# A graph-attention layer on one Trainium2 core: POOL cleans one of the four pieces of each chunk of the adjacency matrix

## The chip, the core and the metric

The kernel runs on one core of a Trainium2 chip. A core has TensorE (PE in the profile, PEld for its weight loads), VectorE (DVE), ScalarE (ACT), GpSimd (POOL) and SyncE (SP), each with its own list of instructions, which wait for each other by semaphores. The metric is the device time of one execution in microseconds; less is better.

## What is computed

One attention layer over a graph of 8192 items and 8192 entities with 64 features each, then a residual sum and a layer normalisation:

```python
def _L0_gnn_ref(item_embs, entity_embs, adj, W, a):
    Wh = item_embs @ W
    We = entity_embs @ W
    scores = (Wh @ a1)[:, None] + (We @ a2)[None, :]
    e = jnp.where(scores > 0, scores, ALPHA * scores)
    e = jnp.where(adj > 0, e, NEG_BIG)
    attention = jax.nn.softmax(e, axis=1)
    entity_emb_weighted = attention @ entity_embs
    h_prime = entity_emb_weighted + item_embs
    return jax.nn.elu(h_prime)

x = _layernorm(x + _L0_gnn_ref(x, entity_embs, adj, W, a), axis=-1)
```

`adj` is an int32 matrix of 8192 x 8192 zeros and ones (256 MB), of which about one in a thousand is set.

## The kernel before

Rows of items are worked in 16 superblocks of 512 (NS = 16, four blocks of 128 rows, NB = 4). The columns of the matrix are taken in four chunks of 2048 (NC = 4, chunk 0 to 3) and, for the products, in 64 tiles of 128 (NT = 64). The loop over tiles of one superblock is called a period here; it is function `period(s)`, written once for each engine.

*Marks.* POOL's queue loads the matrix and turns it from int32 to bf16 on the way (L279, `load_columns`): one chunk comes in two halves of 1024 columns (h = 0, 1), each with its own semaphore `adj_loaded`, into one of six buffers `marks0` to `marks5`. A chunk then holds zeros and ones. *Cleaning* (VectorE's `clean`, L535) makes of them, in place, (value <= 0) + 2^-40, a number near one where no edge stands and a tiny one where an edge stands. A chunk is cleaned in four pieces of 2048 elements a partition: two blocks of rows by 1024 columns each. The pieces of a superblock are numbered q = 0 to 15, four for each chunk; piece 3 of a chunk is the second pair of blocks of its second half. In superblock 0 the pieces are cut otherwise and ScalarE cleans six of them (`BY_ACT`).

*Maxima.* `row_max` (L549) reads one block of a cleaned chunk and the vector `v_bcast` (128 x 2048 elements of bf16 each) and leaves the largest entry of each row. There are 16 in a period. Of a chunk's four blocks, the first two need pieces 0 and 2, the last two need pieces 1 and 3, counted by the semaphore `cleaned`. From the maxima of a superblock `guard` makes the shift of each row, and POOL's `diag_shift` (L308) a diagonal matrix of it, which TensorE needs from the next period on.

*One tile.* Scores are written into PSUM, for singles by ScalarE (L421) and for pairs of tiles by VectorE (`write_pair`, L609, two instructions, one pair of banks `pair_ps`). TensorE adds the transposed marks times the shift (L727), ScalarE takes the exponential (L443 for singles, L437 for pairs), TensorE multiplies by the entities (L739) and counts the sum (L747). A pair's banks can be written again when its exponential is done.

*The order of the work* is written out by hand. In VectorE's `period(s)` the cleaning and the maximum stand at every fourth tile, t = 1, 5, ..., 61 (`MAX_T`, `STEP`), always for superblock s + 1: at each place the piece three ahead is cleaned (`CLEAN_AHEAD`), then the maximum one ahead is taken. Pair writes stand at their tiles between them. POOL's `period(s)` issues eight loads, at t = 7, 15, ..., 63, each once TensorE has finished the tile (`masked`), and the end of the superblock before: `h_and_x` (L325 to L328) at t = 26, `elu_and_x` (L335 to L339) at 34, `centre` (L346, L347) at 46, `normalise` (L353, L354) at 54, all sums and products of two tensors of 256 elements a partition. VectorE has three short steps of that end, `divide` (t = 24), `mean_of_y` (42, L589 and L590) and `variance` (51).

## Time and profile before

| | |
|---|---|
| median of 3 runs | 1215.66 us (1214.42 to 1223.13) |
| profiled execution | 1212.87 us, of which the span of the trace 1211.0 us |
| VectorE busy | 1071.8 us, 89% of the span |
| ScalarE busy | 1047.6 us, 87% |
| TensorE busy | 1020.0 us, 84% |
| POOL busy | 319.8 us, 26% |
| granted TensorE clock, mean | 0.95 of full speed |

Busy time is the time in which an instruction of the engine was under way, whether it moved on or was held up inside; a row "[2.59 <-ACT probs L437]" means that the engine had been idle for 2.59 us until that instruction released it. Rows of a timeline give the start from the beginning of the span and the duration, both in us. Instructions of VectorE can overlap by some hundredths of a microsecond.

### The profile page before, as it was taken

To read this page: it belongs to the slowest core of one execution; us is meant where nothing else is said; L and a number is where in the kernel's file an instruction comes from. 1 tells how busy PE (TensorE), PEld (TensorE's weight loads), DVE (VectorE), ACT (ScalarE), POOL (GpSimd) and SP (SyncE) were. 2 spreads that over 40 slices of the span, in tenths; PEclk is the share of its full clock that TensorE was granted. 3 is DMA by queue.
4 is the path that set the end of the run, shared out by engine and by line. 5 is a ranking of instruction groups with operands and counts; after the bars stand their busy time and mean duration, and the time that the engine had idled before them with its cause. 6 is when DMAs were issued, how large, how long until landed. Compare 5 with 4: busy or idle time off the path is not lost.

```text
span 1211.0 us, 50381 instructions
## 1 busy us (share of the span) xinstructions
PE 1020.0 (84%) x22887; PEld 462.5 (38%) x22887; DVE 1071.8 (89%) x1368; ACT 1047.6 (87%) x1613; POOL 319.8 (26%) x333
## 2 busy tenths in 40 slices
PE   3329898988989898898989889898988989888994
PEld 2114443433434343443434344343434434343442
DVE  7999989899999989999898999999998999999221
ACT  3559989899989989998898999899999989899994
POOL 2010114041321405132150513224141422315022
PEclk8659999999999999999999999999999999999997
DMA  9997778578777767767786786778686778673000
GB/s 219 206 169 131 126 122 149 106 116 141 118 134 129 142 116 117 144 112 135 121 140 120 112 150 114 134 128 147 108 137 123 127 135 137 123 124 60 3 8 5
DMA packets 79078, 147.98 MB, mean 122 GB/s; under 512 B 11088, under 2 KB 13200, under 8 KB 78736
## 3 DMA queue, kind: packets, MB, share of 16 engines
q0 software_dynamic: 65536, 134.23, 66.1%
q1 hardware_dynamic: 13328, 10.54, 3.0%
q8 instruction: 179, 2.93, 0.9%
q14 instruction: 35, 0.29, 0.1%
HBM read 276.84 MB, written 2.13 MB: 230 GB/s over the span
## 4 chain that ended last, share of the span: by engine, by line
PE 37%; DVE 31%; issue 13%; ACT 11%; DMA 5%; POOL 2%; SPq 0%; POOLq 0%; ACTq 0%; DVEq 0%; another core or an unknown queue 0%
PE h_ps L739 17%; DVE junk L549 14%; PE den_ps L747 9%; DVE pair_ps L609 8%; DVE marks L535 6%; PE single_ps L727 6%; DMA marks<-in_adj_dram 4%; ACT single_ps L421 4%; ACT probs L443 3%; PE pair_ps L727 3%; ACT probs L437 2%; PE epi_ps L768 2%; PE epi_ps L769 1%; ACT hsum L406 1%; POOL y_a L336 1%
## 5 line engine op out<-in xcount | busy, mean ns | idle before, releaser
L549 DVE CUSTOM_DVE_ANT_0 junk<-v_bcast,marks 128x2048 bf16<-128x2048 bf16 x256 | 594.5, 2324 | 2.1
L739 PE MATMUL h_ps<-probs,ent_sb 128*32 128x512 f32 x4096 | 545.2, 606 | 2.4 <-issue 1.4
L443 ACT ACTIVATE probs<-single_ps,v2k_col 128x512 f32<-128x512 f32 x672 | 442.6, 682 | 48.6 <-PE single_ps L727 46.8
L421 ACT ACTIVATE single_ps<-w_bcast,v_col 128x512 f32<-128x512 f32 x672 | 465.5, 693 | 4.7
L609 DVE TENSOR_SCALAR pair_ps<-w_bcast,nv_col,vk_col 128x512 f32<-128x512 f32 x352 | 268.2, 807 | 95.5 <-ACT probs L437 95.5
L727 PEld LDWEIGHTS single_ps<-shift_diag,marks 128*32 128x32 bf16 x10752 | 203.1, 98 | 313.6 <-issue 176.3
L727 PE MATMUL single_ps<-shift_diag,marks 128*32 128x128 bf16 x10752 | 263.9, 222 | 48.9 <-ACT single_ps L421 42.9
L747 PE MATMUL den_ps<-probs,ones_f 128*32 128x512 f32 x2048 | 278.6, 611 | 1.2 <-issue 1.2
L279 POOL DMA_DIRECT2D marks<-in_adj_dram x120 | 100.9, 841 | 676.4 <-PE single_ps L727 347.8
L437 ACT ACTIVATE probs<-pair_ps 128x1024 f32<-128x1024 f32 x176 | 180.4, 1025 | 56.2 <-issue 43.6
L727 PE MATMUL pair_ps<-shift_diag,marks 128*32 128x128 bf16 x5632 | 123.9, 222 | 102.1 <-DVE pair_ps L609 97.5
L535 DVE TENSOR_SCALAR marks<-marks 128x2048 bf16<-128x2048 bf16 x250 | 182.1, 729 | 1.6 <-DMA marks<-in_adj_dram 1.5
L727 PEld LDWEIGHTS pair_ps<-shift_diag,marks 128*32 128x32 bf16 x5632 | 90.6, 97 | 163.1 <-DVE pair_ps L609 124.3
L747 PEld LDWEIGHTS den_ps<-probs,ones_f 128*32 128x32 f32 x2048 | 64.1, 113 | 156.9 <-issue 155.7
L739 PEld LDWEIGHTS h_ps<-probs,ent_sb 128*32 128x32 f32 x4096 | 96.9, 112 | 29.4 <-issue 23.4
L339 POOL TENSOR_TENSOR y_a<-y_a,x_all 128x256 f32<-128x256 f32 x16 | 40.3, 2522 | 1.3
L347 POOL TENSOR_TENSOR y_b<-y_a 128x256 f32<-128x256 f32 x16 | 36.7, 2296 | 1.3
L768 PEld LDWEIGHTS epi_ps<-fold,hsum 128*128 128x128 f32 x128 | 19.1, 188 | 41.4 <-issue 37.7
L396 ACT ACTIVATE marks<-marks 128x2048 bf16<-128x2048 bf16 x6 | 11.5, 1910 | 22.9 <-DMA marks<-in_adj_dram 22.9
L308 POOL TENSOR_TENSOR shift_diag<-ident_f,e_cur 128x512 bf16<-128x512 f32 x16 | 16.9, 1057 | 46.1 <-DVE e_cur L567 46.1
L768 PE MATMUL epi_ps<-fold,hsum 128*128 128x64 f32 x128 | 27.8, 299 | 1.2 <-ACT hsum L406 1.2
L353 POOL TENSOR_TENSOR e_rstd<-e_a,minus_half 128x4 f32<-128x4 f32 x16 | 16.5, 1031 | 31.9 <-DVE e_a L597 31.9
(87 smaller groups left out, 334.8 us busy)
## 6 DMA issues: line engine op xcount, KB each, us to landing
marks<-in_adj_dram POOLq DMA_DIRECT2D x128, 1024.0 KB, 9.5
w_bcast<-w_kept_rows SPq DMA_DIRECT2D x16, 256.0 KB, 6.4
ent_sb<-n_L_gnn_entity_embs_dram SPq DMA_DIRECT2D x4, 512.0 KB, 6.8
x_all<-in_x_dram SPq DMA_DIRECT2D x1, 2048.0 KB, 11.5
out_dram<-y_b SPq DMA_DIRECT2D x16, 128.0 KB, 5.8
marks<-in_L_gnn_a_dram SPq DMA_DIRECT2D x2, 0.2 KB, 2.3
w_kept_rows<-w_rows SPq DMA_DIRECT2D x1, 32.0 KB, 6.8
marks<-in_L_gnn_W_dram SPq DMA_DIRECT2D x1, 16.0 KB, 2.0
```

Of the source, the lines that this page charges most:

```text
L279: pool.dma_start(marks[slot(s, c)][:, :, h * HC:(h + 1) * HC], adj_rows[:, s * NB:(s + 1) * NB, at:at + HC])\
L339: pool.tensor_tensor(y_a[:, :, :], y_a[:, :, :], x_all[:, s * NB:(s + 1) * NB, :], ALU.add)\
L421: nc.scalar.activation(single_ps[n % BANKS][:, :], w8_bcast[:, s % TURN, :], ACT.Relu, bias=v8_col[:, t:t + 1]).then_inc(single_written, 1)
L437: nc.scalar.activation(probs[:, t % RING:t % RING + 2, :], pair_ps[:, :, :], ACT.Exp)\
L443: nc.scalar.activation(probs[:, t % RING, :], single_ps[nth_single(k) % BANKS][:, :], ACT.Exp, bias=v2k_col[:, t:t + 1]).then_inc(exp_done, 1)
L535: nc.vector.tensor_scalar(piece, piece, 0.0, NEAR, ALU.is_le, ALU.add).then_inc(cleaned, 1)
L549: nc.vector.tensor_tensor_reduce(out=junk[:, q % 2, :], in0=v_bcast[:, c * QC:(c + 1) * QC], in1=marks[slot(s, c)][:, b, :], scale=1.0, sc ...
L609: nc.vector.tensor_scalar(pair_ps[:, i, :], w8_bcast[:, s % TURN, :], nv8_col[:, t + i:t + i + 1], vk_col[:, t + i:t + i + 1], ALU.max, AL ...
L727: mm = nc.tensor.matmul(bank[g * G:(g + 1) * G, b * P:(b + 1) * P], marks[slot(s, t // CT)][:, b, at:at + G], shift_diag[:, s % TURN, b, : ...
L739: mm = nc.tensor.matmul(h_ps[i * F + g * G:i * F + (g + 1) * G, :], ent_sb[:, t, g * G:(g + 1) * G], probs[:, t % RING, :], start=(pair == ...
L747: mm = nc.tensor.matmul(den_ps[i * G:(i + 1) * G, :], ones_f[:, 0:G], probs[:, (group * GT + i) % RING, :], start=(group == 0), stop=(grou ...
L768: nc.tensor.matmul(epi_ps[:, b, 0:F], hsum[:, b * P:(b + 1) * P], fold[:, :], start=True, stop=True)
```

## The change

Piece 3 of every chunk from superblock 2 on is cleaned by POOL and no longer by VectorE: 4 pieces for each of 14 superblocks. POOL's `clean(s + 1, c)` stands in its period s at t = 1, 11, 27 and 41 for chunks 0 to 3, and waits for the chunk's second half to be loaded. It counts on a semaphore of its own, `pool_cleaned`, for which VectorE's maxima of a chunk's last two blocks now wait too. Superblocks 0 and 1 are as before.

```diff
+        CLEAN_AT = 1, 11, 27, 41
         BY_ACT = 5, 7, 9, 11, 13, 15
 
+        POOL_PIECE = 3
+
+        def by_pool(p):
+            return p >= 2 * NQ and p % NB == POOL_PIECE
+
         def cleaned_before(n):
 
-            return n - sum(q < n for q in BY_ACT)
+            return n - sum(q < n for q in BY_ACT) - sum(by_pool(p) for p in range(n))
...
+            def clean(s, c):
+
+                pool.wait_ge(adj_loaded[slot(s, c)][LH - 1], loads_of_slot(s, c) * 16)
+                piece = marks[slot(s, c)][:, LB:NB, HC:QC]
+                pool.tensor_scalar(piece, piece, 0.0, NEAR, ALU.is_le, ALU.add).then_inc(pool_cleaned, 1)
+
             def period(s):
                 for t in range(NT):
+                    for c in range(NC):
+                        if t == CLEAN_AT[c] and 0 < s < NS - 1:
+                            clean(s + 1, c)
...
             def clean(p):
 
+                if by_pool(p):
+                    return
                 s, n = divmod(p, NQ)
...
-                    dve.wait_ge(cleaned, cleaned_before(s * NQ + c * NB + LB + b // LB + 1))
+                    last = s * NQ + c * NB + LB + b // LB
+                    dve.wait_ge(cleaned, cleaned_before(last + 1))
+                    if by_pool(last):
+                        dve.wait_ge(pool_cleaned, sum(by_pool(p) for p in range(last + 1)))
```

Later line numbers move: L535 becomes L553, L549 becomes L570, L609 becomes L630 and L279 becomes L286; POOL's cleaning is L368. Wherever nothing else is said, line numbers are those of the kernel before.

In the programs as built, VectorE's instructions behind `divide` in period 2, before (ISA with v_bcast is the maximum, `w8_bcast` the scores' other half):

```order
L609 TENSOR_SCALAR pair_ps<-w8_bcast,nv8_col,vk_col 128x512 [waits exp_done]
L609 TENSOR_SCALAR pair_ps<-w8_bcast,nv8_col,vk_col 128x512
L535 TENSOR_SCALAR marks2<-marks2 128x2x1024 [waits adj_loaded21]
L549 ISA junk,vmax_part<-v_bcast,marks2 128x2048 [waits maxed,cleaned]
L549 ISA vmax_part 128x1
L535 TENSOR_SCALAR marks2<-marks2 128x2x1024 [waits adj_loaded21]
L549 ISA junk,vmax_part<-v_bcast,marks2 128x2048 [waits maxed,cleaned]
L549 ISA vmax_part 128x1
```

And now:

```order
L630 TENSOR_SCALAR pair_ps<-w8_bcast,nv8_col,vk_col 128x512 [waits exp_done]
L630 TENSOR_SCALAR pair_ps<-w8_bcast,nv8_col,vk_col 128x512
L553 TENSOR_SCALAR marks2<-marks2 128x2x1024 [waits adj_loaded21]
L570 ISA junk,vmax_part<-v_bcast,marks2 128x2048 [waits maxed,cleaned]
L570 ISA vmax_part 128x1
L570 ISA junk,vmax_part<-v_bcast,marks2 128x2048 [waits maxed,cleaned]
L570 ISA vmax_part 128x1
```

The second of the two cleanings of `marks2` by the second half's semaphore is gone, and two maxima stand one behind the other.

POOL's instructions from `h_and_x` to `centre` in the same period, before:

```order
L327 TENSOR_TENSOR y_a<-y_a,y_b 128x256 [waits pool_epi_step]
L328 TENSOR_TENSOR y_a<-y_a,x_all 128x256 [waits pool_epi_step]
L279 DMA marks3<-in_adj_dram 128x4x1024 [waits masked]
L335 TENSOR_TENSOR y_a<-y_a,y_b 128x256 [waits elu_exp]
L336 TENSOR_TENSOR y_a<-y_a,y_c 128x256 [waits pool_epi_step]
L337 TENSOR_TENSOR y_a<-y_a,minus_one 128x256 [waits pool_epi_step]
L339 TENSOR_TENSOR y_a<-y_a,x_all 128x256 [waits pool_epi_step]
L279 DMA marks4<-in_adj_dram 128x4x1024 [waits masked]
L346 TENSOR_TENSOR y_a<-y_a,e_b 128x256 [waits epi_step]
L347 TENSOR_TENSOR y_b<-y_a 128x256 [waits pool_epi_step]
```

And now:

```order
L334 TENSOR_TENSOR y_a<-y_a,y_b 128x256 [waits pool_epi_step]
L335 TENSOR_TENSOR y_a<-y_a,x_all 128x256 [waits pool_epi_step]
L368 TENSOR_SCALAR marks2<-marks2 128x2x1024 [waits adj_loaded21]
L286 DMA marks3<-in_adj_dram 128x4x1024 [waits masked]
L342 TENSOR_TENSOR y_a<-y_a,y_b 128x256 [waits elu_exp]
L343 TENSOR_TENSOR y_a<-y_a,y_c 128x256 [waits pool_epi_step]
L344 TENSOR_TENSOR y_a<-y_a,minus_one 128x256 [waits pool_epi_step]
L346 TENSOR_TENSOR y_a<-y_a,x_all 128x256 [waits pool_epi_step]
L286 DMA marks4<-in_adj_dram 128x4x1024 [waits masked]
L368 TENSOR_SCALAR marks3<-marks3 128x2x1024 [waits adj_loaded31]
L353 TENSOR_TENSOR y_a<-y_a,e_b 128x256 [waits epi_step]
L354 TENSOR_TENSOR y_b<-y_a 128x256 [waits pool_epi_step]
```

One cleaning stands between `h_and_x` and the load after it, one between the load after `elu_and_x` and `centre`; the rest has kept its order.

POOL's instructions from the shift's diagonal at the end of that period into the next, before:

```order
L308 TENSOR_TENSOR shift_diag<-ident_f,e_cur 128x512 [waits guard_step]
L279 DMA marks5<-in_adj_dram 128x4x1024 [waits masked]
L279 DMA marks0<-in_adj_dram 128x4x1024 [waits masked] x2
L279 DMA marks1<-in_adj_dram 128x4x1024 [waits masked]
L325 TENSOR_TENSOR y_b<-mean_ent,e_flag 128x256 [waits out_stored,epi_step]
```

And now:

```order
L315 TENSOR_TENSOR shift_diag<-ident_f,e_cur 128x512 [waits guard_step]
L286 DMA marks5<-in_adj_dram 128x4x1024 [waits masked]
L368 TENSOR_SCALAR marks4<-marks4 128x2x1024 [waits adj_loaded41]
L286 DMA marks0<-in_adj_dram 128x4x1024 [waits masked]
L368 TENSOR_SCALAR marks5<-marks5 128x2x1024 [waits adj_loaded51]
L286 DMA marks0<-in_adj_dram 128x4x1024 [waits masked]
L286 DMA marks1<-in_adj_dram 128x4x1024 [waits masked]
```

A cleaning stands behind the last load of a period (`marks5`, second half) and one behind the first load of the next; the second of them waits for that last load of `marks5`.

## Rows read from the trace of the kernel before

**Rows 1.** Halves of one period: PE, PEld, DVE, ACT, POOL busy, PE clock, DMA.
```profile
282.00:317.00 35.00, 32.16 (x749) 15.49 (x742) 31.07 (x39) 30.90 (x48) 3.71 (x5) 1.00 0.70 117
317.00:352.00 35.00, 30.83 (x708) 13.30 (x697) 34.43 (x46) 31.97 (x52) 15.97 (x16) 0.95 0.80 141
```

**Rows 2.** Chain that ended last, 281 to 353 us: start us, us, what.
```profile
306.57 0.86 PE den_ps L747 x8
...
351.12 1.53 DVE pair_ps L609 x2
```

**Rows 3.** VectorE in order of time, first half: start us, us, instruction [idle before].
```profile
291.91 1.53 DVE L609 TENSOR_SCALAR pair_ps<-w_bcast,nv_col,vk_col 128x512 f32<-128x512 f32 x2 [2.59 <-ACT probs L437]
293.35 0.68 DVE L535 TENSOR_SCALAR marks<-marks 128x2048 bf16<-128x2048 bf16 x1
...
300.41 0.68 DVE L535 TENSOR_SCALAR marks<-marks 128x2048 bf16<-128x2048 bf16 x1
...
304.05 1.53 DVE L609 TENSOR_SCALAR pair_ps<-w_bcast,nv_col,vk_col 128x512 f32<-128x512 f32 x2 [0.62 <-ACT probs L437]
```

**Rows 4.** VectorE in order of time, second half, same columns.
```profile
318.66 0.90 DVE L535 TENSOR_SCALAR marks<-marks 128x2048 bf16<-128x2048 bf16 x1
319.59 2.29 DVE L549 CUSTOM_DVE_ANT_0 junk<-v_bcast,marks 128x2048 bf16<-128x2048 bf16 x1
...
321.81 0.69 DVE L535 TENSOR_SCALAR marks<-marks 128x2048 bf16<-128x2048 bf16 x1
322.41 2.28 DVE L549 CUSTOM_DVE_ANT_0 junk<-v_bcast,marks 128x2048 bf16<-128x2048 bf16 x1
...
327.02 2.70 DVE L549 CUSTOM_DVE_ANT_0 junk<-v_bcast,marks 128x2048 bf16<-128x2048 bf16 x1
...
329.65 1.52 DVE L609 TENSOR_SCALAR pair_ps<-w_bcast,nv_col,vk_col 128x512 f32<-128x512 f32 x2
331.09 0.68 DVE L535 TENSOR_SCALAR marks<-marks 128x2048 bf16<-128x2048 bf16 x1
331.68 2.28 DVE L549 CUSTOM_DVE_ANT_0 junk<-v_bcast,marks 128x2048 bf16<-128x2048 bf16 x1
...
334.41 0.69 DVE L535 TENSOR_SCALAR marks<-marks 128x2048 bf16<-128x2048 bf16 x1
```

**Rows 5.** POOL in order of time over the same period, same columns.
```profile
289.95 0.80 POOL L279 DMA_DIRECT2D marks<-in_adj_dram  x1 [8.10 <-PE pair_ps L727]
...
318.27 0.73 POOL L328 TENSOR_TENSOR y_a<-y_a,x_all 128x256 f32<-128x256 f32 x1
322.01 0.80 POOL L279 DMA_DIRECT2D marks<-in_adj_dram  x1 [3.01 <-PE single_ps L727]
...
326.63 0.94 POOL L337 TENSOR_TENSOR y_a<-y_a,minus_one 128x256 f32<-128x256 f32 x1
327.65 2.66 POOL L339 TENSOR_TENSOR y_a<-y_a,x_all 128x256 f32<-128x256 f32 x1
332.12 0.78 POOL L279 DMA_DIRECT2D marks<-in_adj_dram  x1 [1.81 <-PE pair_ps L727]
```

**Rows 6.** POOL's groups in the first 80 us: busy us, mean ns of one.
```profile
L291 POOL MEMSET marks<- 128x512 bf16 x1 | 0.5, 522 | 0.0
L285 POOL TENSOR_SCALAR_AFFINE_SELECT ident_f<-ident_f 128x128 f32<-128x128 f32 x1 | 0.3, 289 | 0.2 <-POOL ident_f L283 0.2
...
L288 POOL MEMSET marks<- 128x128 f32 x1 | 0.2, 202 | 0.0
```

**Rows 7.** POOL's groups of two-tensor operations over the run.
```profile
L347 POOL TENSOR_TENSOR y_b<-y_a 128x256 f32<-128x256 f32 x16 | 36.7, 2296 | 1.3
...
L308 POOL TENSOR_TENSOR shift_diag<-ident_f,e_cur 128x512 bf16<-128x512 f32 x16 | 16.9, 1057 | 46.1 <-DVE e_cur L567 46.1
...
L354 POOL TENSOR_TENSOR y_b<-y_a,e_rstd 128x256 f32<-128x256 f32 x16 | 9.7, 608 | 1.3
```

**Rows 8.** DMA issues: count, KB each, median us from issue to landing.
```profile
marks<-in_adj_dram POOLq DMA_DIRECT2D x128, 1024.0 KB, 9.5
```

More of the change, by code:

```diff
@@ L185, in gat_resnorm_kernel @@
         act_cleaned = sem("act_cleaned")
+        pool_cleaned = sem("pool_cleaned")
         pool_const = sem("pool_const")
```

## The prediction

> **What bounds the kernel now.** I read first the busy times by stretch, then the chain of waits, and then VectorE's and POOL's rows side by side in order of time. They are taken from one period of the loop over superblocks (about 281 to 351 us). The other periods have the same rows, some with the first half a little longer.
>
> The period has two halves. From 282 to 317 us no engine fills the stretch: VectorE is busy for 31.07 of 35 us, TensorE for 32.16, ScalarE for 30.90. From 317 to 352 us VectorE is busy for 34.43 of 35 us, TensorE for 30.83, ScalarE for 31.97 [rows 1]. The chain of waits says the same: it runs over TensorE's products in the first half, changes to VectorE's pair write at 317 us, and stays on VectorE until the pair write at 351.12 [rows 2]. So a microsecond on VectorE in the second half is a microsecond of the period, while in the first half VectorE has idle time ahead of its pair writes, 2.59 us before the one at 291.91 and 0.62 us before the one at 304.05 [rows 3], and what it loses or wins there is mostly swallowed.
>
> The second thing to see is that VectorE and POOL hold each other up. L549 takes 2.28 us undisturbed and L535 0.68 [rows 4]. POOL's L337 began at 326.63 and ended at 327.57; L549 stood there from 327.02 and took 2.70 us, 0.42 more, until 329.72. POOL's next instruction, L339, stood from 327.65 and needed 2.66 us, until 330.31, that is 0.59 us behind the end of L549, though the same sum at L328 took 0.73 [rows 4, 5]. L535 at 318.66, begun under L328, took 0.90 [rows 4, 5]. So the one that comes second waits until the first has finished its whole instruction, and a waiting POOL instruction gets its turn before VectorE's next one. The pair writes (L609) are not held up: they take their 1.52 us with POOL beside them (329.65, under L339) [rows 4, 5].
>
> **The change part by part.** *Removed:* 56 cleanings of VectorE, four in each of 14 periods, as the order of the two programs shows. One cleaning is 0.60 us from its start to the start of the next (321.81 to 322.41) [rows 4]. Per period two of them lie in the first half (tiles 1 and 17), where the waits for ScalarE behind them take the gain: I count nothing. Two lie in the second half, the fourth piece of chunk 2 (321.81) [rows 4] and that of chunk 3 (tile 49): 2 x 0.60 = 1.20 us per period.
>
> *Added:* 56 instructions on POOL, each one tensor in, one tensor out, 2048 elements a partition. No row of before shows this instruction. From below: POOL's memset gains (522 - 202)/384 = 0.83 ns an element, and its one instruction that reads one tensor and writes one (the affine select) takes 289 ns for 128 elements, so 289 + 1920 x 0.83 = 1.88 us [rows 6]. From above: its sums of two tensors go from 608 ns at 256 elements to 1057 ns mean at 512, 1.75 ns an element, and 608 + 1792 x 1.75 = 3.75 us [rows 7]. I take 1.88, since the affine select is the only row with one input. The Trainium skill (GPSIMD Engine Reference, Engine selection) calls one-input elementwise work on GpSimd roughly line rate; at the 1.2 GHz of its Specifications 2048 elements would be 1.71 us, an estimate, and the sum below would then be 24 us and not 29.
>
> Where the four passes of a period fall, with 1.88 us each:
>
> Chunk 0 stands behind the load at 289.95, so it starts at 290.75. VectorE waits for ScalarE then and next writes a pair (291.91), and its first instruction that can be held up is L535 at 293.35; the pass ends at 292.63 [rows 3, 5]. Cost nothing; at 3.75 us it is 1.15.
>
> Chunk 1 waits for a load issued at 289.95, which lands after 9.5 us (median) [rows 5, 8]: start 299.45, in the middle of a pair write, end 301.33. L535 at 300.41 waits 0.92; behind it VectorE waits 0.62 us for ScalarE anyway (304.05), and the removed cleaning of tile 17 returns 0.60 [rows 3]. Cost nothing; at 3.75 us, 2.79 - 1.22 = 1.57.
>
> Chunk 2 stands behind L328, done at 319.00. L535 holds VectorE until 319.56, then POOL has its turn until 321.44, and L549, which stood at 319.59, is 1.85 us late [rows 4, 5]. No pair write lies there to cover it. Less the cleaning it saves: 1.85 - 0.60 = 1.25. At 3.75 us: 3.12.
>
> Chunk 3 stands behind the load at 332.12, done at 332.90, and its own data, asked for at 322.01, are there by 331.5 [rows 5, 8]. L549 (331.68) ends at 333.96, POOL runs until 335.84, and L535 at 334.41 is 1.43 us late: 1.43 - 0.60 = 0.83 [rows 4, 5]. At 3.75 us: 2.70.
>
> *The queues behind the passes.* POOL's load at 322.01 comes 0.57 us after the end of chunk 2's pass and is not late; L346, behind chunk 3's pass, waits for VectorE's L590 anyway and is late by about as much as VectorE itself is. Behind chunk 1's pass, which waits for its data, stands one load, whose data VectorE takes up only in the second half: covered. The new wait of VectorE (L549 for POOL's count, with the pair writes queued behind it) is met first by chunk 0: L549 needs the piece behind the cleaning of 293.35, and it is there at 292.63 [rows 3].
>
> *Sum:* 1.25 + 0.83 = 2.08 us a period, times 14 = 29 us. The profiled execution took 1212.87 us, so 1242 us; the median of the runs lies 2.8 us above it: 1245 us.
>
> **The rivals.** *The pass does not block VectorE (faster).* All POOL instructions that held up VectorE here read two tensors; the row of a one-input pass beside L549 or L535 doesn't exist. If one read stream leaves VectorE its inputs, the passes are free and the 1.20 us of the second half come back in all 14 periods: 17 us, 1199 us. It decides once a pass holds VectorE for less than 0.60 us. For it: nothing in the rows but that gap. Against it: L347, which reads only one tensor, if twice, is held up as L339 is (2296 ns mean against 608 for L354's product) [rows 7]. The Trainium skill (SBUF — State Buffer, Who interferes with whom) speaks against it and against the change: a VectorE instruction with two SBUF inputs competes with any GpSimd instruction that reads SBUF, and one in a two-port mode with any; the first holds the pair for its whole instruction. By that rule the time is the forecast's, and the rows of L337, L339 and L549 agree with it.
>
> *The passes slide under pair writes (no change).* Chunks 2 and 3 are late, VectorE and POOL move against each other, and the new meeting point may be a pair write, which covers 1.43 us of a pass (329.65 to 331.09, where the next cleaning began) [rows 4]. Then each costs 1.88 - 1.43 - 0.60 = -0.15 us, 4 us in all: 1211 us. For it: pair writes come again and again in the second half. Against it: both passes are tied to VectorE's own steps (L328 to the divide, the load to the pairs that VectorE writes), so they slide together.
>
> *The pass is dear (slower still).* At 3.75 us the four costs are 1.15 + 1.57 + 3.12 + 2.70 = 8.54 us a period, 120 us, 1335 us. For it: two operations for each element, and bf16 in and out. At 3.1 us it is 0.50 + 0.92 + 2.47 + 2.05 = 5.94, 83 us, 1299 us.
>
> **How the numbers follow.** The forecast with a pass of 1.8 to 2.6 us has 0.48, the dear pass 0.19, the free pass 0.17, the covered pass 0.16. So faster by over 1% 0.17, within 1% (about what a measurement of this kernel tells from no change) 0.16, slower 0.67. The range goes from the free pass, 1198 us, to a pass of 3.1 us, 1298 us; half of the first and the dearest of the second stay out, some 16 in 100. The forecast alone would range from 1243 (a pass of 1.8 us) to 1271 (2.6 us).
>
> **What would show it.** The new POOL rows would give the price of a pass: 1.9 us alone, up to 2.2 us longer where it waits for L549. L549 or the cleaning after the pass of chunk 2 should take about 1.9 us longer than 2.28 or 0.68, once a period, and after chunk 3's about 1.4. VectorE's busy time would hardly fall, although 56 x 0.68 = 38 us of work left it, because waiting counts as busy. The chain of waits should lie on VectorE for more of the span. I am wrong if L549 keeps its 2.28 us beside the passes, if they land beside pair writes, or if the first half turns out to pay for the two removed cleanings after all.

## The result and the profile after

| | before | after |
|---|---|---|
| median of 4 runs | 1215.52 us (1214.42 to 1223.13) | 1481.37 us (1480.3 to 1482.29) |
| span of the profiled execution | 1211.0 us | 1479.9 us |
| granted TensorE clock, mean | 0.95 | 0.873 |

The ratio is 1.216 (95% interval 1.210 to 1.222): 266 us slower. The forecast was 1245 us, with 1298 as its upper end.

The first part of the page after gives the busy time of each engine, its share of the span and its instructions, and the first line of the fourth part the chain that ended last, by engine:

```profile
PE 1096.8 (74%) x22887; PEld 491.1 (33%) x22887; DVE 1313.8 (89%) x1312; ACT 1051.8 (71%) x1613; POOL 739.3 (50%) x389
...
DVE 30%; PE 29%; issue 23%; POOL 9%; DMA 5%; ACT 4%; SPq 0%; POOLq 0%; ACTq 0%; DVEq 0%; another core or an unknown queue 0%
```

VectorE has 56 instructions less and is busy for 242 us more; its share, 89%, is the same as before. A share alone would have hidden the whole loss. POOL has 56 instructions more and is busy for 420 us more, 7.5 us for each. The chain lies on POOL for 9% of the span.

The groups of instructions after (busy us, mean ns of one | idle time before, and its releaser):

```profile
L570 DVE CUSTOM_DVE_ANT_0 junk<-v_bcast,marks 128x2048 bf16<-128x2048 bf16 x256 | 686.7, 2688 | 2.1
...
L368 POOL TENSOR_SCALAR marks<-marks 128x2048 bf16<-128x2048 bf16 x56 | 427.1, 7628 | 12.3 <-DMA marks<-in_adj_dram 11.7
...
L630 DVE TENSOR_SCALAR pair_ps<-w_bcast,nv_col,vk_col 128x512 f32<-128x512 f32 x352 | 268.0, 806 | 116.7 <-ACT probs L453 116.7
...
L553 DVE TENSOR_SCALAR marks<-marks 128x2048 bf16<-128x2048 bf16 x194 | 304.6, 1571 | 1.5 <-DMA marks<-in_adj_dram 1.4
...
L611 DVE TENSOR_SCALAR e_b<-e_a 128x4 f32<-128x4 f32 x16 | 37.1, 2317 | 0.6
```

VectorE's same groups before:

```profile
L549 DVE CUSTOM_DVE_ANT_0 junk<-v_bcast,marks 128x2048 bf16<-128x2048 bf16 x256 | 594.5, 2324 | 2.1
L609 DVE TENSOR_SCALAR pair_ps<-w_bcast,nv_col,vk_col 128x512 f32<-128x512 f32 x352 | 268.2, 807 | 95.5 <-ACT probs L437 95.5
L535 DVE TENSOR_SCALAR marks<-marks 128x2048 bf16<-128x2048 bf16 x250 | 182.1, 729 | 1.6 <-DMA marks<-in_adj_dram 1.5
...
L590 DVE TENSOR_SCALAR e_b<-e_a 128x4 f32<-128x4 f32 x16 | 2.8, 173 | 0.6
```

The new row is L368: 7628 ns for a pass that the forecast took at 1880. In VectorE the maxima (L570) take 92 us more than the 594.5 of before, and the 194 cleanings that are left (L553) take 304.6 us, 163 more than 194 x 0.729 us, the mean of one before. The tiny `mean_of_y` step (L611) takes 34 us more. That is 290 us of VectorE being held up. Its waits for ScalarE ahead of the pair writes (L630) grew by 21 us (95.5 before), and 56 x 0.60 = 34 us of cleanings went away: 277 us, against 266 measured. (L611 and the cleaning behind it overlap while both are held, so a few us are counted twice.)

Where the passes fall in one period is seen side by side in two timelines of after (start, duration, instruction, idle before). POOL:

```profile
411.88 7.10 POOL L368 TENSOR_SCALAR marks<-marks 128x2048 bf16<-128x2048 bf16 x1
...
420.56 8.11 POOL L368 TENSOR_SCALAR marks<-marks 128x2048 bf16<-128x2048 bf16 x1 [0.71 <-DMA marks<-in_adj_dram]
...
451.30 7.52 POOL L368 TENSOR_SCALAR marks<-marks 128x2048 bf16<-128x2048 bf16 x1
...
469.94 7.10 POOL L368 TENSOR_SCALAR marks<-marks 128x2048 bf16<-128x2048 bf16 x1
```

And VectorE, in the same stretch:

```profile
413.04 1.53 DVE L630 TENSOR_SCALAR pair_ps<-w_bcast,nv_col,vk_col 128x512 f32<-128x512 f32 x2 [2.56 <-ACT probs L453]
414.47 5.07 DVE L553 TENSOR_SCALAR marks<-marks 128x2048 bf16<-128x2048 bf16 x1
...
421.66 7.56 DVE L553 TENSOR_SCALAR marks<-marks 128x2048 bf16<-128x2048 bf16 x1
...
450.99 0.90 DVE L553 TENSOR_SCALAR marks<-marks 128x2048 bf16<-128x2048 bf16 x1
451.92 6.46 DVE L570 CUSTOM_DVE_ANT_0 junk<-v_bcast,marks 128x2048 bf16<-128x2048 bf16 x1
...
469.86 7.20 DVE L611 TENSOR_SCALAR e_b<-e_a 128x4 f32<-128x4 f32 x1
474.39 3.20 DVE L553 TENSOR_SCALAR marks<-marks 128x2048 bf16<-128x2048 bf16 x1
```

In this period the four passes are where the forecast put them [rows 3 to 5], and each holds VectorE up. An L553 under chunk 0's pass needs 5.07 us instead of 0.68 (4.4 late). One under chunk 1's, which itself had waited for a maximum, needs 7.56 (6.9 late). The maximum under chunk 2's needs 6.46 instead of 2.28 (4.2 late). The steps under chunk 3's are done only at 477.59, two instructions that take 0.17 and 0.68 us alone. (Over the run chunk 3's pass meets these steps in 5 of its 14 periods and a maximum in the other 9. In 4 of those 9 a pair write lies over its first 1.5 us, and the maximum is only 2.8 to 2.9 us late.) The pair write at 413.04 keeps its 1.53 us under a pass, as it did before [rows 4]. No wait of VectorE for `pool_cleaned` stands anywhere among its waits, and its waits for loaded marks did not grow (1.4 us, 1.5 before; the chain lies on the loads for 4% of the span in both): VectorE is held inside its instructions, so the loss shows as busy time and not as idle time.

### The profile page after: what moved, and what is told of

It is laid out like the page before. It is cut to its first block, busy times and chain, and to the rows that moved or that the text cites. A ratio compares the mean times of both kernels' runs of the same rounds, so it can differ in the third digit from the quotient of the medians.

```text
span 1479.9 us, 50381 instructions
## 1 busy us (share of the span) xinstructions
PE 1096.8 (74%) x22887; PEld 491.1 (33%) x22887; DVE 1313.8 (89%) x1312; ACT 1051.8 (71%) x1613; POOL 739.3 (50%) x389
## 4 chain that ended last, share of the span: by engine, by line
DVE 30%; PE 29%; issue 23%; POOL 9%; DMA 5%; ACT 4%; SPq 0%; POOLq 0%; ACTq 0%; DVEq 0%; another core or an unknown queue 0%
PE h_ps L760 13%; DVE junk L570 12%; DVE marks L553 9%; DVE pair_ps L630 7%; PE den_ps L768 7%; POOL marks L368 6%; PE single_ps L748 5%; DMA marks<-in_adj_dram 4%; PE pair_ps L748 3%; PE epi_ps L789 2%; ACT probs L453 2%; ACT single_ps L437 1%; POOL marks L286 1%; ACT probs L459 1%; PE epi_ps L790 1%
## 5 line engine op out<-in xcount | busy, mean ns | idle before, releaser
L570 DVE CUSTOM_DVE_ANT_0 junk<-v_bcast,marks 128x2048 bf16<-128x2048 bf16 x256 | 686.7, 2688 | 2.1
L760 PE MATMUL h_ps<-probs,ent_sb 128*32 128x512 f32 x4096 | 579.5, 642 | 1.5 <-issue 0.8
L368 POOL TENSOR_SCALAR marks<-marks 128x2048 bf16<-128x2048 bf16 x56 | 427.1, 7628 | 12.3 <-DMA marks<-in_adj_dram 11.7
L286 POOL DMA_DIRECT2D marks<-in_adj_dram x120 | 97.7, 815 | 576.8 <-PE pair_ps L748 299.7
L630 DVE TENSOR_SCALAR pair_ps<-w_bcast,nv_col,vk_col 128x512 f32<-128x512 f32 x352 | 268.0, 806 | 116.7 <-ACT probs L453 116.7
L748 PE MATMUL pair_ps<-shift_diag,marks 128*32 128x128 bf16 x5632 | 139.9, 239 | 289.8 <-DVE pair_ps L630 285.0
L748 PE MATMUL single_ps<-shift_diag,marks 128*32 128x128 bf16 x10752 | 272.6, 228 | 55.5 <-ACT single_ps L437 43.9
L553 DVE TENSOR_SCALAR marks<-marks 128x2048 bf16<-128x2048 bf16 x194 | 304.6, 1571 | 1.5 <-DMA marks<-in_adj_dram 1.4
L768 PE MATMUL den_ps<-probs,ones_f 128*32 128x512 f32 x2048 | 289.1, 635 | 0.4 <-issue 0.4
L760 PEld LDWEIGHTS h_ps<-probs,ent_sb 128*32 128x32 f32 x4096 | 102.4, 118 | 28.5 <-issue 22.1
L344 POOL TENSOR_TENSOR y_a<-y_a,minus_one 128x256 f32<-128x256 f32 x16 | 38.7, 2417 | 1.3
L332 POOL TENSOR_TENSOR y_b<-mean_ent,e_flag 128x256 f32<-128x256 f32 x16 | 10.0, 624 | 55.3 <-DVE y_a L604 55.1
L611 DVE TENSOR_SCALAR e_b<-e_a 128x4 f32<-128x4 f32 x16 | 37.1, 2317 | 0.6
```

Source lines behind the costliest of these rows:

```text
L286: pool.dma_start(marks[slot(s, c)][:, :, h * HC:(h + 1) * HC], adj_rows[:, s * NB:(s + 1) * NB, at:at + HC])\
L368: pool.tensor_scalar(piece, piece, 0.0, NEAR, ALU.is_le, ALU.add).then_inc(pool_cleaned, 1)
L553: nc.vector.tensor_scalar(piece, piece, 0.0, NEAR, ALU.is_le, ALU.add).then_inc(cleaned, 1)
L570: nc.vector.tensor_tensor_reduce(out=junk[:, q % 2, :], in0=v_bcast[:, c * QC:(c + 1) * QC], in1=marks[slot(s, c)][:, b, :], scale=1.0, sc ...
L630: nc.vector.tensor_scalar(pair_ps[:, i, :], w8_bcast[:, s % TURN, :], nv8_col[:, t + i:t + i + 1], vk_col[:, t + i:t + i + 1], ALU.max, AL ...
L748: mm = nc.tensor.matmul(bank[g * G:(g + 1) * G, b * P:(b + 1) * P], marks[slot(s, t // CT)][:, b, at:at + G], shift_diag[:, s % TURN, b, : ...
```

## The experiments

Diffs are against the kernel before or after, as said. Each experiment is compared with the kernel before as it ran beside it on the same chip: 1220.24 us for the price, the passes aside, the memsets and chunk 2 alone; 1209.1 for the cheap pass and the pieces left out; 1212.62 for chunks 0 and 1 alone, the second half and the earlier end; 1209.18 for chunk 3 alone and the pairs of chunks. "Held" means longer than alone.

**The price of the pass.** Kernel before, with a list of single POOL instructions behind its last step, where nothing else runs; one profile.

```diff
+            price(pool.tensor_scalar(half, half, 0.0, NEAR, ALU.is_le, ALU.add))
+            price(pool.tensor_scalar(flat, flat, 0.0, NEAR, ALU.is_le, ALU.add))
+            price(pool.tensor_scalar(flat[:, 0:1024], flat[:, 0:1024], 0.0, NEAR, ALU.is_le, ALU.add))
+            price(pool.tensor_scalar(flat[:, 0:512], flat[:, 0:512], 0.0, NEAR, ALU.is_le, ALU.add))
+            price(pool.tensor_scalar(flat, flat, 0.0, None, ALU.is_le))
+            price(pool.tensor_scalar(flat, flat, 1.0, 1.0, ALU.mult, ALU.add))
+            price(pool.tensor_scalar(flat, flat, 1.0, None, ALU.add))
+            price(pool.tensor_scalar(wide_f, wide_f, 0.0, NEAR, ALU.is_le, ALU.add))
...
+            price(pool.tensor_tensor(flat, flat, flat_b, ALU.add))
...
+            price(pool.tensor_copy(flat_b, flat))
```

> The kernel before, with a row of POOL instructions behind its last step, one after the other, when no other engine has work: the cleaning pass in the change's form (2 x 1024 elements), flat with 2048, 1024 and 512, with one operation, with mult and add, with add alone, the same in fp32, sums of two tensors, copies and a memset. The output is not touched by them. Theory 'the pass is dear by itself': the change's form takes 7.1 us here too, 1024 elements about half, 512 a quarter; by the form it then shows whether the second operation, bf16 or the comparison makes the price (half the time with one operation; under 4 us in fp32; under 4 us with mult and add). Rival 'VectorE makes it long': alone it takes 1.9 to 3.8 us and the 7.1 us of the changed kernel are waiting.

POOL's timeline of that list; L402 to L409 are the first eight lines of the diff in their order, L411 the sum of two tensors, L413 the copy:

```profile
1212.41 7.10 POOL L402 TENSOR_SCALAR marks<-marks 128x2048 bf16<-128x2048 bf16 x1
1219.59 7.08 POOL L403 TENSOR_SCALAR marks<-marks 128x2048 bf16<-128x2048 bf16 x1
1226.76 3.63 POOL L404 TENSOR_SCALAR marks<-marks 128x1024 bf16<-128x1024 bf16 x1
1230.46 1.92 POOL L405 TENSOR_SCALAR marks<-marks 128x512 bf16<-128x512 bf16 x1
1232.47 5.37 POOL L406 TENSOR_SCALAR marks<-marks 128x2048 bf16<-128x2048 bf16 x1
1237.92 1.90 POOL L407 TENSOR_SCALAR marks<-marks 128x2048 bf16<-128x2048 bf16 x1
1239.90 5.37 POOL L408 TENSOR_SCALAR marks<-marks 128x2048 bf16<-128x2048 bf16 x1
1245.35 7.09 POOL L409 TENSOR_SCALAR marks<-marks 128x2048 f32<-128x2048 f32 x1
...
1257.97 4.04 POOL L411 TENSOR_TENSOR marks<-marks 128x2048 bf16<-128x2048 bf16 x1
...
1266.66 1.89 POOL L413 COPY marks<-marks 128x2048 bf16<-128x2048 bf16 x1
```

The pass takes 7.10 us with VectorE silent, so its length in the kernel is its own price and not the meeting with VectorE. Two blocks of 1024 or one row of 2048, bf16 or fp32, make no difference. The operations do: comparison and sum 7.1 us, either of them alone 5.37, product and sum 1.90. From 512 to 2048 elements it gains (7.08 - 1.92)/1536 = 3.4 ns an element.

**The pass beside the kernel.** Kernel before, with all its own cleanings, and the same operation at the same four places over a spare buffer of 1600 elements. VectorE waits for none of it.

```diff
+            def aside(s, c):
+
+                pool.wait_ge(adj_loaded[slot(s, c)][LH - 1], loads_of_slot(s, c) * 16)
+                pool.tensor_scalar(spare[:, :, :], spare[:, :, :], 0.0, NEAR, ALU.is_le, ALU.add).then_inc(passed, 1)
+                pool.wait_ge(passed, (s - 2) * NC + c + 1)
```

> The kernel before, whole, and at the change's four places in POOL's list a pass of the same operation over a spare buffer of 2 x 800 elements, for which VectorE never waits; VectorE cleans all pieces itself. Theory 'blocked': a pass of 1600/2048 x 7.1 = 5.55 us holds VectorE as in the prediction's working, with this price 3.0 + 3.9 + 5.5 + 5.1 us in a period, 14 times, less what the changed kernel also showed less than that working (266 of 307 us): 1425 to 1465 us. Rival 'waiting': the loss comes from VectorE's new wait for POOL's count or from pieces that are clean too late; there is no such wait here: 1214 to 1230 us.

The profiled run took 1422.66 us, 202 more than before (a second one 1448.66): most of the loss stands although no instruction of VectorE waits for a pass. The groups of VectorE that are held, with a pass of 5.6 to 7.7 us:

```profile
L562 DVE CUSTOM_DVE_ANT_0 junk<-v_bcast,marks 128x2048 bf16<-128x2048 bf16 x256 | 701.1, 2740 | 2.1
...
L548 DVE TENSOR_SCALAR marks<-marks 128x2048 bf16<-128x2048 bf16 x250 | 284.9, 1140 | 1.4 <-DMA marks<-in_adj_dram 1.2
```

They have gained 107 and 103 us. The theory that VectorE waits for POOL's result falls; so does the forecast's rival by which a pass that reads one tensor leaves VectorE alone.

**A pass that only writes.** Kernel before, with four memsets of 1600 elements in place of each such pass.

```diff
+                for i in range(4):
+                    pool.memset(spare[:, :, :], 0.0).then_inc(passed, 1)
+                    pool.wait_ge(passed, ((s - 2) * NC + c) * 4 + i + 1)
```

> As the run with passes aside, but each pass is four memsets of 1600 elements of the spare buffer, 1.42 us each, 5.7 us in all: POOL writes and reads nothing. Theory 'any POOL instruction blocks VectorE': the four memsets stop VectorE's L549 one after the other, some 2 to 4 us for each place, 1300 to 1420 us. Theory 'only the shared reads block L549, and L535 is held by any': L549 keeps 2.28 us, L535 is late by up to 1.4 us where it meets a memset, at most 2 us a period: 1214 to 1245 us. Rival 'POOL is just too busy': its loads come late whatever it does, as with the passes aside.

Measured: 1284.53 us (1276.4 and 1292.65), ratio 1.054 (1.037 to 1.071). VectorE's timeline while the memsets of chunk 2 run (447.01 to 453.35) and those of chunk 3 (455.91 to 462.23):

```profile
449.62 0.87 DVE L548 TENSOR_SCALAR marks<-marks 128x2048 bf16<-128x2048 bf16 x1
450.42 2.27 DVE L562 CUSTOM_DVE_ANT_0 junk<-v_bcast,marks 128x2048 bf16<-128x2048 bf16 x1
...
452.62 1.28 DVE L548 TENSOR_SCALAR marks<-marks 128x2048 bf16<-128x2048 bf16 x1
453.82 2.27 DVE L562 CUSTOM_DVE_ANT_0 junk<-v_bcast,marks 128x2048 bf16<-128x2048 bf16 x1
...
457.46 1.92 DVE L548 TENSOR_SCALAR marks<-marks 128x2048 bf16<-128x2048 bf16 x1
459.41 2.29 DVE L562 CUSTOM_DVE_ANT_0 junk<-v_bcast,marks 128x2048 bf16<-128x2048 bf16 x1
```

The maximum keeps its 2.28 us beside an instruction that reads nothing; the cleaning is held for up to 1.2 us, less than one memset (1.43 us). So it is POOL's reading that holds the maximum. The loss, 64 us, is above the range of the theory that this bears out, since short holds are many: over the run the cleanings gained 59 us (241.5 against 182.1), the step L603 9 and the maxima 4, VectorE's waits for POOL's sums grew by 10, and those for ScalarE fell by 14 (81.6 against 95.5), which makes 68. Its waits for loaded marks grew by 2.6 us only, yet the chain lies on the memsets for 14% of the span and on the loads for 12% (4% before), so late loads, the rival of this run, are not ruled out here.

**One pass at a time.** Kernel after, with POOL's pass left in for one chunk alone and VectorE cleaning the piece of the other three, as before. For chunk 2 (the others differ in the number):

```diff
-            return p >= 2 * NQ and p % NB == POOL_PIECE
+            return p >= 2 * NQ and p % NQ == 2 * NB + POOL_PIECE
...
-                        if t == CLEAN_AT[c] and 0 < s < NS - 1:
+                        if c == 2 and t == CLEAN_AT[c] and 0 < s < NS - 1:
```

Chunk 2:

> The changed kernel with chunk 2's pass alone (14 passes, behind h_and_x, in the half in which VectorE has no idle time); VectorE cleans the other pieces. By the prediction's working with 7.1 us: 7.07 late less 0.60 saved, 6.5 us a period, 91 us: 1295 to 1310 us. If the halves don't matter and all four passes cost alike, a quarter of 266 us: 1282 us. Rival 'waiting': 1214 to 1225 us.

Chunk 3:

> The changed kernel (is_le and add) with chunk 3's pass alone, behind the load of tile 39. In the changed kernel it held VectorE's small e_b step and the cleaning behind it for 7.0 us in the half without idle time. Carried whole less the saved cleaning: 6.4 us a period, 90 us, 1.074 of before. If, as with chunks 0 and 1, up to 2.5 us are taken up by waits elsewhere: 55 us, 1.045. If the sum of the four passes alone makes the whole (38, 38, 57 and this one against 266 us), this one costs 133 us, 1.11.

Chunk 0:

> The changed kernel (is_le and add, 7.1 us) with chunk 0's pass alone, in the first half. In the changed kernel it made L553 4.4 us late. If the first half swallows lateness as it swallows gains (the waits of 0.6, 0.2 and 0.5 us behind it): 3.0 us a period, 42 us, 1.035 of before. If it is carried whole, the saved cleaning counting nothing: 62 us, 1.051.

Chunk 1:

> The changed kernel with chunk 1's pass alone, also in the first half. There it made L553 6.9 us late. Swallowed in part as with chunk 0: 5.5 us a period, 77 us, 1.063 of before. Carried whole: 97 us, 1.080. Rival 'waiting for the load': the pass waits up to 2.2 us for its data with POOL's later loads behind it; if this is what costs, VectorE waits for marks and the time goes above 1.09.

| passes | median us | ratio (interval) | us more | a period |
|---|---|---|---|---|
| chunk 0 | 1249.96 | 1.032 (1.028 to 1.037) | 37 | 2.7 |
| chunk 1 | 1249.51 | 1.032 (1.028 to 1.036) | 37 | 2.6 |
| chunk 2 | 1276.09 | 1.047 (1.040 to 1.054) | 56 | 4.0 |
| chunk 3 | 1295.45 | 1.071 (1.067 to 1.075) | 86 | 6.2 |

Chunk 2 came out below what was expected, and its timelines show why. POOL's pass, which first waited for a maximum until 469.9, and the next maximum on VectorE:

```profile
467.86 9.12 POOL L368 TENSOR_SCALAR marks<-marks 128x2048 bf16<-128x2048 bf16 x1
```

```profile
469.97 6.57 DVE L570 CUSTOM_DVE_ANT_0 junk<-v_bcast,marks 128x2048 bf16<-128x2048 bf16 x1
```

The maximum ended at 476.54, before the pass did (476.98), and needs 2.28 us alone: it was let in at about 474.3, some 4.4 us into the pass. In the kernel after, too, every maximum held by a pass ends 0.43 to 0.45 us ahead of it, whether it stood there from the pass's start or came 1.5 us later, and a maximum begun 0.5 us before the pass ends keeps its 2.28 us. So there is a point in the pass from which maxima are no longer held. It is no fixed share of a pass: beside the passes aside, 5.6 us with 1600 elements, the maxima end 0.7 us behind the pass. What sets it stays open. A cleaning in that place is held to the end: in two periods of this run one stood there and took 7.47 and 7.24 us.

Chunk 3's pass is carried whole: 6.2 us a period, in the half in which VectorE has no idle time. In the first half a part is swallowed. For chunk 0 VectorE's cleanings gained 60.5 us (232.5 - 236 x 0.729), its waits for ScalarE fell by 13.2 (82.3 against 95.5), and 14 x 0.60 = 8.4 went away: 39 us, 37 measured. For chunk 1 the waits fell further, to 65.7, and the loss is half of the 77 us expected.

**Two passes at a time.** The same edit with two chunks each.

> The changed kernel with the passes of chunks 0 and 1, both in the first half. Alone they cost 38 us each, after VectorE's waits for ScalarE gave back 1.4 and 2.5 of 3.8 us a period. If these waits can be spent only once: 4.4 + 6.9 - 0.6 - 2.5 to 3.8 us, 6.9 to 8.2 us a period, 97 to 115 us, 1.080 to 1.095. If the two add up: 76 us, 1.063.

> The changed kernel with the passes of chunks 2 and 3, both in the second half. If they add up: 57 us and what chunk 3 costs alone. If they take more together, the excess of the four passes over their sum lies here; if they take as much as alone, it lies between the halves.

Chunks 2 and 3 gave 1328.59 us, ratio 1.100 (1.095 to 1.106): 119 us, less than the 142 of the two alone. Alone, chunk 3's pass met the step L611 in 13 of 14 periods; here it meets a maximum in 8, which is let in before the pass ends. Chunks 0 and 1 gave 1373.25 us, ratio 1.135 (1.132 to 1.138): 164 us, where the two alone give 74 and 115 was the most expected. The two pairs together make 283, near the 266 of the whole change, so what the single passes leave unexplained lies between chunk 0 and chunk 1. VectorE's timeline of that run:

```profile
473.07 1.53 DVE L630 TENSOR_SCALAR pair_ps<-w_bcast,nv_col,vk_col 128x512 f32<-128x512 f32 x2 [1.38 <-ACT probs L453]
474.51 5.06 DVE L553 TENSOR_SCALAR marks<-marks 128x2048 bf16<-128x2048 bf16 x1
...
481.70 7.56 DVE L553 TENSOR_SCALAR marks<-marks 128x2048 bf16<-128x2048 bf16 x1
...
491.38 1.52 DVE L630 TENSOR_SCALAR pair_ps<-w_bcast,nv_col,vk_col 128x512 f32<-128x512 f32 x2
...
506.06 1.53 DVE L630 TENSOR_SCALAR pair_ps<-w_bcast,nv_col,vk_col 128x512 f32<-128x512 f32 x2 [3.56 <-ACT probs L453]
```

Between the two held cleanings there is one maximum and no pair write, so the next pair comes 18.3 us after the last. Over that run TensorE's waits for the pair writes are 222.1 us (97.5 before), and VectorE's own waits for ScalarE, which one late cleaning shortened, are 117.6 us (95.5 before): there is no idle time left that takes anything up. VectorE's account agrees: cleanings 162.5 us longer, waits 22.1 longer, 28 x 0.60 = 16.8 gone, 168 against 164 measured. That the starved pair of banks is what turns the sum into more than its parts is the reading that these rows allow; no run changed the order of the pair writes to show it.

**The same change with a cheap pass.** Kernel after, with a product and a sum in place of comparison and sum. It writes 2^-17 where no edge stands, instead of one.

```diff
-                pool.tensor_scalar(piece, piece, 0.0, NEAR, ALU.is_le, ALU.add).then_inc(pool_cleaned, 1)
+                pool.tensor_scalar(piece, piece, NEAR - FAR, FAR, ALU.mult, ALU.add).then_inc(pool_cleaned, 1)
```

> The changed kernel, with POOL's pass written with mult and add instead of is_le and add: a mark 0 becomes 2^-17 and a mark 1 becomes 2^-40, which serves the same mask. Alone this pass took 1.90 us where is_le and add took 7.10. Theory 'only the price of the pass was wrong': the prediction's working with 1.90 us gives 1245 us. If VectorE's maximum (L549) is held only while POOL still reads (4.2 of 7.1 us in the changed kernel, so about 1.1 of 1.90 us), chunk 2 costs 0.5 and chunk 3 0.85 us a period: 1235 us. Rival 'the removed cleanings count in both halves': 4 x 0.60 less 1.9 + 1.4 us and less chunk 1's 0.9: 1230 to 1245 us, not to be told from the first. Rival 'any pass of POOL costs its place in the queue': well above 1260 us.

Measured: 1228.32 us (1227.4 to 1229.99), ratio 1.016 (1.010 to 1.022), 19 us slower. The 1209.1 of before is the median of 19 runs, from 1203.38 to 1218.64. The passes and, in the second fence, VectorE's instructions that meet them (the pass of 462.17 first waited for a maximum):

```profile
432.69 1.90 POOL L369 TENSOR_SCALAR marks<-marks 128x2048 bf16<-128x2048 bf16 x1
441.04 1.89 POOL L369 TENSOR_SCALAR marks<-marks 128x2048 bf16<-128x2048 bf16 x1 [2.00 <-DMA marks<-in_adj_dram]
462.17 3.82 POOL L369 TENSOR_SCALAR marks<-marks 128x2048 bf16<-128x2048 bf16 x1
476.39 1.98 POOL L369 TENSOR_SCALAR marks<-marks 128x2048 bf16<-128x2048 bf16 x1
```

```profile
433.79 1.53 DVE L631 TENSOR_SCALAR pair_ps<-w_bcast,nv_col,vk_col 128x512 f32<-128x512 f32 x2 [2.52 <-ACT probs L454]
...
442.29 1.19 DVE L554 TENSOR_SCALAR marks<-marks 128x2048 bf16<-128x2048 bf16 x1
...
464.17 3.96 DVE L571 CUSTOM_DVE_ANT_0 junk<-v_bcast,marks 128x2048 bf16<-128x2048 bf16 x1
...
476.99 1.41 DVE L612 TENSOR_SCALAR e_b<-e_a 128x4 f32<-128x4 f32 x1
```

With the price that the forecast had assumed, the places are the forecast's: chunk 0's pass lies under VectorE's idle time and a pair write, chunk 1's holds a cleaning for 0.5 us, chunk 2's a maximum for 1.7 (1.85 forecast), chunk 3's the step L612 for 1.2 (1.43 forecast). The expectation that a maximum is held for only 1.1 us of such a pass fails: it is held for nearly all of it.

**What the removed cleanings were worth.** Three kernels leave the four pieces out altogether: for all chunks, for chunks 0 and 1, for chunks 2 and 3. Neither engine cleans them, and to keep a race away they aren't loaded either.

```diff
+                blocks = LB if h and by_pool(s * NQ + c * NB + POOL_PIECE) else NB
+                pool.dma_start(marks[slot(s, c)][:, 0:blocks, h * HC:(h + 1) * HC],
...
-                        if t == CLEAN_AT[c] and 0 < s < NS - 1:
-                            clean(s + 1, c)
+                        pass
```

> The kernel before without the cleaning of the four pieces of each superblock from the third on, on any engine, and without their load (a quarter of each second half's bytes): the buffers keep cleaned marks of earlier superblocks, so the output is another one. It shows what a pass that costs nothing could bring at most. By the prediction's working (1.20 us a period in the second half): 1199 us. If the first half's cleanings count as well: 2.4 us a period, 1182 us. If TensorE or ScalarE bound the kernel as closely as VectorE: 1208 to 1216 us.

> As the run without all four pieces, but only those of chunks 0 and 1, whose cleanings VectorE has in the first half of a period; the other two are cleaned by VectorE. The prediction counted nothing for them: 1213 to 1218 us. If they count in full, 14 x 1.20 = 17 us: 1199 us.

> As the run without all four pieces, but only those of chunks 2 and 3, whose cleanings VectorE has in the second half. The prediction counted them in full, 14 x 1.20 = 17 us: 1199 us. If half of a loss or gain of VectorE in that half is taken up elsewhere: 1207 us.

Chunks 0 and 1 left out: 1211.8 us, ratio 1.002 (0.999 to 1.006), nothing; VectorE's waits for ScalarE rose from 95.5 to 118.8 us there and took the saved time back. Chunks 2 and 3: 1194.3 us, ratio 0.988 (0.981 to 0.994), 15 us faster, where 17 were forecast. All four: 1209.78 us, ratio 0.999 (0.995 to 1.003), nothing again. The first two agree with the two halves of the period; why the third isn't the second stays open. As these kernels also load less, the 15 us can't be put down to the cleanings alone.

**Can the gain of the second half be had?** Kernel after with the cheap pass, for chunks 2 and 3 alone, moved to tiles 24 and 47.

```diff
-        CLEAN_AT = 1, 11, 27, 41
+        CLEAN_AT = None, None, 24, 47
```

> POOL cleans with mult and add (1.90 us) the fourth piece of chunks 2 and 3 alone, at places where VectorE's next instructions are pair writes: chunk 2 at tile 24, ahead of h_and_x, chunk 3 at tile 47, behind centre. Theory 'a pass costs only what no pair write or idle time covers, and only the second half's cleanings are worth something': the gain of the run without those cleanings (0.988 of before) less 0.2 us a period: 0.987 to 0.993 of the time before. Rival 'h_and_x and what follows it, 1.9 us later, move the two-tensor operations against VectorE': the gain is lost, 0.998 to 1.005.

Measured: 1233.9 us (1229.32 to 1244.85), ratio 1.020 (1.012 to 1.029), worse than the rival had it. POOL's timeline behind the pass:

```profile
463.02 1.90 POOL L369 TENSOR_SCALAR marks<-marks 128x2048 bf16<-128x2048 bf16 x1
...
466.01 2.66 POOL L335 TENSOR_TENSOR y_a<-y_a,y_b 128x256 f32<-128x256 f32 x1
468.75 2.66 POOL L336 TENSOR_TENSOR y_a<-y_a,x_all 128x256 f32<-128x256 f32 x1
...
472.39 3.27 POOL L343 TENSOR_TENSOR y_a<-y_a,y_b 128x256 f32<-128x256 f32 x1 [0.23 <-ACT y_c L429]
```

The pass is out of the way, but the sums behind it, 0.72 to 0.78 us each in the mean before, now meet the maxima and take 2.66 to 3.27 us. POOL's share of the chain is 12%, 2% before. An earlier end of superblock, meant to fill the first half's idle time (kernel before, `DIVIDE_AT` 24 to 16, `H_AT` 26 to 17, the steps behind them 9 to 11 tiles earlier, `TURN_FROM` 8 to 4), brought no gain either:

```diff
-        H_AT, SUM_AT, CENTRE_AT, NORM_AT = 26, 34, 46, 54
+        H_AT, SUM_AT, CENTRE_AT, NORM_AT = 17, 25, 35, 43
```

> The kernel before with the end of the superblock before moved to earlier tiles on all engines (turn from unit 4, divide 16, h_and_x 17, exponential 22, sums 25, mean 32, centre 35, variance 40, normalise 43), nothing else. In the kernel before, POOL's two-tensor operations hold VectorE's L535 and L549 for about 1.7 us a period (0.22 + 0.37 + 0.42 + 0.30 + 0.34), nearly all in the half without idle time. Theory: what of this moves into the first half is swallowed there by the waits for ScalarE: 0.980 to 0.995 of before. Rival 'they meet VectorE as often wherever they stand, and TensorE gets its turn work in the stretch that it bounds': 0.998 to 1.010.

Measured: 1256.81 us (1246.55 to 1258.44), ratio 1.036 (1.030 to 1.042). VectorE's waits for ScalarE did fall, from 95.5 to 64.9 us, but its waits for TensorE's `epi_ps` ahead of `divide` rose from 13.1 to 54.8, and its maxima took 18 us more (612.2 against 594.5). No run here that does the whole work is faster than the kernel before.

## Why the prediction was right and wrong

*The price of a pass* is the step that failed. The forecast took 1.88 us from the affine select and memset, with 3.75 us from two-tensor sums as the upper bound; the pass takes 7.1. It chose its neighbours by the number of tensors read, and the price goes by the operations: the product and sum takes 1.90 us, what the forecast assumed, and comparison and sum almost four times that. The upper bound failed with it, since it too was a line through other operations. No row of POOL in the trace of before had a comparison and a sum over a long tensor, so nothing bounded this price, and the range was drawn as if something did.

The Trainium skill (GPSIMD Engine Reference, Engine selection) calls one-input elementwise work on GpSimd roughly line rate, by which 1.71 us was estimated; the product and sum (1.90) and the copy (1.89) come near it, the pass at 7.10 does not, and there the measurement decides.

*Where the passes fall and what they hold* was right in the main: the four places, POOL's turn behind a running VectorE instruction, the pair writes left alone, no wait at `pool_cleaned`. Only chunk 3's pass met the step L611 or a maximum, where the forecast had a cleaning. With a pass of 1.9 us the terms of the second half measured 1.7 and 1.2 us (1.85 and 1.43 forecast, before the saved cleanings), and the kernel lost 19 us (12 to 26 by the interval) where the sum says 29 and the sum with the two measured terms 24.

*That a held instruction stands for the whole pass* was right for the cleaning, and too much for the maximum, which was let in some 4.4 us into a pass of 7.1 and so came 4.2 us late. With 7.1 us in the forecast's own working the chunks cost 4.5, 4.9, 6.5 and 6.1 us a period, 307 us in all. Less 7.1 - 4.2 = 2.9 us for chunk 2, times 14, that is about 266, the measured loss. The agreement is luck: chunk 3's pass met maxima too, which this leaves out, and the parts measured one by one are 2.7, 2.6, 4.0 and 6.2 us, 216 us together.

*"Cost nothing" for chunks 0 and 1* held at 1.9 us, as far as the cheap pass in all four places can show it, but not at 7.1: 37 us each alone and 164 together, the largest share of the loss. That idle time swallows a delay is true up to its size, and two delays without a pair write between them had no such time at all.

*The removed cleanings*, nothing in the first half and 17 us in the second, agree with two of the three runs without them (nothing, and 15 us). The third, all four left out, gave nothing, so this term is not shown.

*VectorE's busy time* was to hardly fall; it rose by 242 us, for the same reason that the price was off. Its share of the chain was to rise; it is 30%, 31% before, and what rose is "issue" (13 to 23%) and POOL (2 to 9%).

*The rivals.* The free pass is refuted by the pass over spare data. The covered pass came about in part: a pair write lay over the start of chunk 3's pass in 4 of its 14 periods, and too little of 7.1 us was covered by it. The dear pass came nearest, but its price of 3.75 us, 1335 us in all, was still half of what the pass takes.

## What to carry to other kernels

Before work moves to an engine on which its exact operation has not run, measure that operation alone: the row of another operation with the same number of inputs is no bound, neither from below nor from above. Where two engines hold each other up, as here, the price of a moved instruction can be up to its whole duration on the other engine, charged to the one that was to be relieved, and it shows there as busy time with an unchanged share. Slack that takes up one delay should not be counted for a second one; that the waiting engines must be fed in between is the reading of chunks 0 and 1, and not tested.

## What the runs showed of the hardware

On POOL a tensor_scalar over 2048 elements a partition took 7.1 us with comparison and sum, 5.37 with either alone, and 1.90 with product and sum, the same in fp32 as in bf16 where both were run; a sum of two tensors, with twice the reading, took 4.04.

A maximum that reads two tensors was released some 4.4 us into POOL's 7.1 us, a cleaning only at its end; beside memsets the maximum kept its 2.27 to 2.29 us, and the cleaning, alone 0.68, took up to 1.92. The Trainium skill (SBUF — State Buffer, Who interferes with whom) says that a VectorE instruction with two inputs in SBUF competes only with a GpSimd instruction that reads, and one in a two-port mode with any, and that who comes first holds the ports that the two engines share for the whole instruction; the memsets and the cleanings agree, while the early release of the maximum does not, and there the measurement decides. Nor does the start in a row tell who comes first: in 4 periods of the kernel after, the maximum's row begins 0.3 to 0.6 us ahead of chunk 3's pass and is held all the same (7.28 us at 1277.32, the pass at 1277.94).

TensorE's granted clock fell from 0.95 to 0.873 in the mean, in a run in which it waited longer for the pair writes (285.0 us, 97.5 before). The clock by fortieths of the span, in tenths, after:

```profile
PEclk8679998898889978899998879988789898888998
```

Before, nearly all of these digits from the fifth on are 9. TensorE does the same products in 1096.8 us of busy time instead of 1020.0; how much of the loss this carries was not separated from VectorE's.
